# One pipeline over all expert blocks, with the expert numbers packed into integers

## What was changed

The 23 blocks run as one pipeline. The shared down projection's first half stands before the last ranks instead of behind block 0; VectorE makes the second table in pieces between the first blocks, and does the first half of the shared hidden values earlier. A small matmul multiplies the table's expert numbers by powers of 16 and so packs six of them into one integer; TensorE reads four such integers (one for the first five blocks, three for the others) and takes the numbers out by shifts and masks. SyncE reads the places of a set ahead of its gathers. In the diff, a line that is only "..." marks what is left out.

```diff
+DIGITS = 6
+PACKS = (BLOCKS - EARLY + DIGITS - 1) // DIGITS
...
-        before_sb = sb("before_sb", [P, P])
+        before_sb = sb("before_sb", [P, P + PACKS])
...
+        packed = [sb(f"packed{i}", [1, PACKS], I32) for i in range(2)]
...
+        pack_at = proj_bank["k"][0:1, 424:424 + PACKS]
...
-            for n in range(BLOCKS):
+            def find(n):
                 late = n >= EARLY
-                if n == 0 or n == EARLY:
-                    sp.wait_ge(table_ready, 1 + late)
-                    for done, batches in zip(scattered, (SEEN, B - SEEN)[:1 + late]):
-                        sp.wait_ge(done, 16 * batches * TOP_K)
+                row = n - EARLY * late
+                return sp.value_load(table[late][row:row + 1, 0:1]).with_bounds(min_val=0, max_val=CANDIDATES)
+
+            def gather(n, c):
                 if n >= IN_FLIGHT:
                     sp.wait_ge(y_out[n % IN_FLIGHT], 16 * (n // IN_FLIGHT))
-                row = n - EARLY * late
-                c = sp.value_load(table[late][row:row + 1, 0:1], min_val=0, max_val=CANDIDATES)
                 sp.dma_start(xg[n % IN_FLIGHT][:], xs[bass.ds(c * P, P), :]).then_inc(in_xg[n % IN_FLIGHT], 16)
+
+            sp.wait_ge(table_ready, 1)
+            found = [find(n) for n in range(EARLY)]
+            sp.wait_ge(scattered[0], 16 * SEEN * TOP_K)
+            for n in range(EARLY):
+                gather(n, found[n])
+            sp.wait_ge(table_ready, 2)
+            found += [find(n) for n in range(EARLY, IN_FLIGHT)]
+            sp.wait_ge(scattered[1], 16 * (B - SEEN) * TOP_K)
+            for n in range(EARLY, IN_FLIGHT):
+                gather(n, found[n])
+            for n in range(IN_FLIGHT, BLOCKS):
+                gather(n, find(n))
...
                 if r == LAST:
-                    pe.wait_ge(k_free, PROJ_USES * PAIRS)
+                    pe.wait_ge(packed_ready, 1)
                 elif r:
...
+            def pack_experts(late):
+                pe.wait_ge(table_step, 6 * (late + 1))
+                if late:
+                    pe.wait_ge(counts_read, 2)
+                else:
+                    pe.wait_ge(k_free, PROJ_USES * PAIRS)
+                pe.matmul(pack_at, table_f[late][:, 1:2], before_sb[:, P:], start=True, stop=True).then_inc(pack_done, 1)
+
+            def load_experts(late, pack):
+                pe.wait_ge(packed_ready, late + 1)
+                value = pe.value_load(packed[late][0:1, pack:pack + 1]).with_bounds(min_val=0, max_val=16 ** DIGITS - 1)
+                first, end = (EARLY + DIGITS * pack, min(EARLY + DIGITS * (pack + 1), BLOCKS)) if late else (0, EARLY)
+                for n in range(first, end):
+                    experts[n] = ((value >> 4 * (n - first)) & 15).with_bounds(min_val=0, max_val=E_ROUTED)
+
             last = PAIRS - 1
...
             logits(3)
+            pack_experts(0)
             gate_up(0, 1)
+            experts = {}
+            load_experts(0, 0)
             x2_transposes(LAST)
             pe.wait_ge(ez_ready, 4)
             ranks(3)
             logits(LAST)
-
-            def block_expert(n):
-                late = n >= EARLY
-                row = n - EARLY * late
-                return pe.value_load(table[late][row:row + 1, 1:2], min_val=0, max_val=E_ROUTED)
...
-            def blocks(first, end):
-
-                experts = {first: block_expert(first)}
-                block_transpose(first)
-                block_transpose(first + 1)
-                block_gate_up(first, experts[first])
-                experts[first + 1] = block_expert(first + 1)
-                for n in range(first, end):
-                    if n + 2 < end:
-                        block_transpose(n + 2)
-                    if n + 1 < end:
-                        block_gate_up(n + 1, experts[n + 1])
-                    if n + 2 < end:
-                        experts[n + 2] = block_expert(n + 2)
-                    if n == BLOCKS - 1:
-                        pe.wait_ge(xglo_ready, BLOCKS)
-                        gate_up(1, 0)
-                    if n > first:
-                        block_down(n - 1, experts.pop(n - 1))
-                    elif not first:
-                        pe.wait_ge(in_down, 16)
-                        down_step(0)
-                    block_hidden_transpose(n)
-                    if n == BLOCKS - 1:
-                        pe.wait_ge(hid_ready, BLOCKS)
-                        gate_up(1, 1)
-                block_down(end - 1, experts[end - 1])
-
+            block_transpose(0)
+            block_transpose(1)
+            pe.wait_ge(in_down, 16)
+            down_step(0)
             pe.wait_ge(ez_ready, LAST + 1)
             ranks(LAST)
-            pe.wait_ge(table_ready, 1)
-            blocks(0, EARLY)
-            pe.wait_ge(table_ready, 2)
-            blocks(EARLY, BLOCKS)
+            block_gate_up(0, experts[0])
+            for n in range(BLOCKS):
+                if n + 2 < BLOCKS:
+                    block_transpose(n + 2)
+                if n + 1 < BLOCKS:
+                    block_gate_up(n + 1, experts[n + 1])
+                else:
+                    pe.wait_ge(xglo_ready, BLOCKS)
+                    gate_up(1, 0)
+                if n == 1:
+                    pack_experts(1)
+                if n >= 2 and n < 2 + PACKS:
+                    load_experts(1, n - 2)
+                if n:
+                    block_down(n - 1, experts.pop(n - 1))
+                block_hidden_transpose(n)
+            pe.wait_ge(hid_ready, BLOCKS)
+            gate_up(1, 1)
+            block_down(BLOCKS - 1, experts[BLOCKS - 1])
             pe.wait_ge(counts_read, 2)
...
                     dve.tensor_tensor(exists[:], exists[:], early[:], ALU.subtract).then_inc(table_step, 1)
+                    yield
                 else:
...
                 dve.tensor_tensor_scan(upto[:], present[:], none[:], 0.0, ALU.add, ALU.add).then_inc(table_step, 1)
+                yield
                 dve.wait_ge(table_step, n + 2)
                 dve.tensor_scalar(below[:], upto[:], partition_f[:], None, ALU.is_le).then_inc(table_step, 1)
+                yield
                 if not late:
                     dve.scalar_tensor_tensor(early[:], upto[:], float(EARLY), full[:], ALU.is_le, ALU.mult).then_inc(table_step, 1)
+                    yield
                 else:
                     dve.memset(carrier[:, 0:1], 0.0).then_inc(table_step, 1)
                 dve.wait_ge(table_step, n + 4)
                 dve.tensor_reduce(table_f[late][:, 0:1], below[:], AX, ALU.add).then_inc(table_step, 1)
+                yield
                 dve.tensor_reduce(table_f[late][:, 1:2], below[:].rearrange(by_expert, e=E_ROUTED)[:, :, ROWS - 1], AX,
                                   ALU.add).then_inc(table_step, 1)
                 dve.wait_ge(table_step, n + 6)
                 dve.tensor_copy(table[late][:], table_f[late][:]).then_inc(table_ready, 1)
+                yield
+                dve.wait_ge(pack_done, late + 1)
+                dve.tensor_copy(packed[late][:], pack_at).then_inc(packed_ready, 1)
...
             finish(norm)
+            gate_hidden(0)
             copy_o(15, 3)
             x2_lo(3)
-            finish(first_table)
+            run(first_table, 5)
             add_attention(B - 1, use + 1)
             norm = norm2_steps(B - 1, use + 1)
             run(norm, 2)
+            finish(first_table)
             choice = choose_steps(3)
...
             place(3)
-            gate_hidden(0)
-            finish(choose_steps(LAST))
-            finish(weight_steps(LAST))
+            gate_hidden(1)
...
-            def blocks(first, end):
-
-                block_lo(first)
-                block_lo(first + 1)
-                if not first:
-                    place(LAST)
-                    gate_hidden(1)
-                block_hidden(first)
-                for n in range(first, end):
-                    if n > first:
-                        block_hidT(n - 1)
-                    if n + 2 < end:
-                        block_lo(n + 2)
-                    if n + 1 < end:
-                        block_hidden(n + 1)
-                    if n == 0:
-                        add_shared(0)
-                        finish(table_steps(1))
-                    if n == BLOCKS - 1:
-                        hidden(0)
-                block_hidT(end - 1)
-
-            blocks(0, EARLY)
-            blocks(EARLY, BLOCKS)
+            choice = choose_steps(LAST)
+            run(choice, 2)
+            block_lo(0)
+            run(choice, 1)
+            block_lo(1)
+            finish(choice)
+            finish(weight_steps(LAST))
+            place(LAST)
+            last_table = table_steps(1)
+            run(last_table, 1)
+            add_shared(0)
+            run(last_table, 2)
+            block_hidden(0)
+            for n in range(BLOCKS):
+                if n:
+                    block_hidT(n - 1)
+                if not n:
```

(47 more changed lines are left out.)

## The program it belongs to

```python
x = x + tanh(g_xattn[0]) * attention(layernorm(x), ctx, mask, Wq, Wk, Wv, Wo, 16)
x = x + tanh(g_ffn[0]) * ffn(layernorm(x))
# ffn(x), t = 1024 tokens, h = 128, i = 256, e = 8:
shared = (silu(x @ shared_gate.T) * (x @ shared_up.T)) @ shared_down.T
probs = sigmoid(x @ router_w.T + routing_bias)
scores, indices = top_k(probs, 2)
scores = scores / sum(scores)
w = zeros(t, 8); w[token, indices] += scores
g = silu(einsum('th,ehi->tei', x, gate_w))
u = einsum('th,ehi->tei', x, up_w)
combined = einsum('tei,eih,te->th', g * u, down_w, w)
return shared + combined
```

## Baseline

| | |
|---|---|
| median of three runs | 203.15 us (202.46 to 203.49) |
| the profiled execution: its own time | 202.81 us |
| its span in the profile | 201.0 us |
| TensorE busy | 169.8 us, 84% of the span |
| VectorE / GpSimd / ScalarE busy | 132.7 / 111.1 / 107.4 us |
| mean granted TensorE clock | 0.95 |
| chain that ended last, TensorE / VectorE / issue / DMA | 61% / 13% / 8% / 6% |

### One profiled run, no edit

One profiled execution on the slowest core, in us unless ns is written; L12 is line 12 of the kernel. 1 busy time (PEld: TensorE's weight loads), 2 busy tenths in 40 slices (PEclk: granted clock), 3 DMA queues, 4 the chain that ended last, 5 costly groups with the idle time before them and its releaser, 6 DMA issues.

```text
span 201.0 us, 4721 instructions
## 1 busy us (share of the span) xinstructions
PE 169.8 (84%) x1400; PEld 142.2 (71%) x1400; DVE 132.7 (66%) x609; ACT 107.4 (53%) x399; POOL 111.1 (55%) x146
## 2 busy tenths in 40 slices
PE   7997797999998999989999988728677999999510
PEld 7775586988898987889978776626555876778410
DVE  2686997559795867767577876675652566663325
ACT  4648898178774586790686853115242555554200
POOL 5278888727978168754068765643053265555300
PEclk9999999999999999996999999975997899999985
DMA  6999972700000000010000000131033012221063
GB/s 166 297 391 408 398 276 82 286 0 16 2 3 13 2 3 28 17 40 0 3 0 18 13 29 17 40 81 40 0 81 85 27 47 69 52 66 34 6 184 130
DMA packets 10984, 17.35 MB, mean 86 GB/s; under 512 B 1947, under 2 KB 6817, under 8 KB 10832
## 3 DMA queue, kind: packets, MB, share of 16 engines
q1 hardware_dynamic: 9072, 14.02, 20.5%
q0 software_dynamic: 1312, 2.25, 3.6%
q10 hardware_dynamic: 576, 0.79, 1.1%
HBM read 9.99 MB, written 7.51 MB: 87 GB/s over the span
## 4 chain that ended last, share of the span: by engine, by line
PE 61%; DVE 13%; issue 8%; DMA 6%; ACT 4%; POOL 4%; SPq 2%; POOLq 0%; DVEq 0%; ACTq 0%
PE misc L383 8%; PE o_bank L372 7%; PE pt L618 7%; PE s_even L347 5%; PE pt L357 4%; DMA wv_raw<-wvT 3%; PE proj_q L304 3%; DVE probs L900 2%; ACT probs L687 2%; PE pt L607 2%; PE proj_k L304 2%; DMA probs<-ys 2%; PE proj_q L305 2%; PE proj_q L306 2%; PE proj_k L306 2%
## 5 line engine op out<-in xcount | busy, mean ns | idle before, releaser
L687 ACT ACTIVATE probs<-probs,negmax 128x128 f32<-128x128 f32 x128 | 49.9, 392 | 9.5 <-DVE negmax L900 9.5
L1286 POOL TENSOR_TENSOR probs<-probs,rinv 128x512 f32<-128x512 f32 x32 | 33.2, 1049 | 28.5 <-DVE rinv L914 28.3
L1391 POOL DMA_INDIRECT ys<-probsT,xg x23 | 22.6, 984 | 28.0 <-ACT probsT L819 16.5
L687 ACT ACTIVATION_READ_ACCUMULATOR probs<-probs,negmax 128x1 f32 x128 | 24.2, 189 | 0.0
L347 PE MATMUL s_even<-kT,qT 64*128 64x128 f32 x128 | 18.3, 283 | 3.1 <-issue 3.0
L1316 POOL DMA_INDIRECT xs<-xrow,slot x16 | 16.3, 1020 | 8.3 <-DVE slot L1006 4.3
L900 DVE CUSTOM_DVE_ANT_0 probs<-s_even,mask 128x128 f32<-128x128 f32 x64 | 17.9, 280 | 4.5 <-issue 4.5
L618 PEld LDWEIGHTS pt<-down_sb,v 128*128 128x128 f32 x92 | 12.1, 190 | 11.0 <-issue 10.7
L347 PEld LDWEIGHTS s_even<-kT,qT 64*128 64x128 f32 x128 | 15.4, 187 | 5.4 <-issue 4.7
L618 PE MATMUL pt<-down_sb,v 128*128 x92 | 16.1, 297 | 3.6 <-DVE v L1209 2.3
L383 PE MATMUL misc<-wo_sb,oT 128*128 128x128 f32 x128 | 17.8, 297 | 1.1 <-DVE oT L922 1.1
(11 more groups left out here) (268 smaller groups left out, 453.7 us busy)
## 6 DMA issues: line engine op xcount, KB each, us to landing
xs<-pad SPq DMA_DIRECT2D x5, 858.0 KB, 5.5
xg<-xs SPq DMA_DIRECT2D x23, 66.0 KB
down_sb<-down SPq DMA_DIRECT2D x1, 1152.0 KB, 9.0
gu_raw<-gu SPq DMA_DIRECT2D x3, 256.0 KB, 6.3
wk_raw<-wkT SPq DMA_DIRECT2D x2, 256.0 KB, 4.1
wq_raw<-wqT SPq DMA_DIRECT2D x2, 256.0 KB, 5.0
mask<-mask SPq DMA_DIRECT2D x8, 64.0 KB, 2.1
wv_raw<-wvT SPq DMA_DIRECT2D x2, 256.0 KB, 6.4
```

Of the source, the lines that this page charges most:

```text
L687: e = act.activation(probs[:, r, l, :], probs[:, r, l, :], ACT.Exp, bias=negmax[:, r, l:l + 1], scale=-1.0, accum_out=rowsum[:, r, l:l + 1])
L1286: pool.tensor_tensor(quad, quad, rinv[:, r, 4 * u:4 * u + 4].unsqueeze(2).to_broadcast([P, 4, P]), ALU.mult).then_inc(norm_done, 1)
L1391: pool.indirect_dma_start(out=ys, out_offset=bass.IndirectOffsetOnAxis(ap=xg[n % IN_FLIGHT][:, P:P + 1].bitcast(U32), axis=0), in_=y_sb[n ...
```

## A guess before measuring

TensorE was taken to set the pace of the expert blocks: 8.2 us goes, 2.0 for block 5's stall, 1.0 for the down projection and 0.5 for gate work and reads come in, some 4.7 us less: 198.4 us, range 195.2 to 200.8.

## On the chip

Faster: a run takes 4.7% less time than it did.

| | before | after |
|---|---|---|
| median of ten runs each | 204.05 us (202.46 to 206.99) | 194.76 us (192.32 to 197.77) |
| the profiled execution: its own time | 202.81 us | 194.88 us |
| its span | 201.0 us | 193.0 us |
| TensorE busy, share of the span | 84% | 87% |

The ratio is 0.9531, with a 95% interval from 0.9475 to 0.9588, which is 9.6 us of 204.05. It leaves out executions in a slower state, over 1.5% above the fastest of the same kernel; the medians hold all runs.

A forecast was written before the change was run, and what follows sets the result against it.

The forecast's parts named there:

- The read of an expert number hides behind matmuls, so packing gains nothing in the steady part: TensorE once the pipeline is full: each block's number read hides behind its matmuls, so packing gains nothing there.
- 8.2 us above the steady pace between block 0 and 8 would go: TensorE, block 0 to 8: 21.05 us where eight blocks at 1.61 need 12.9; the 8.2 us above that goes.
- Block 5 would stall for 2.0 us because the scatter comes late: Block 5 in the single pipeline: its rows come about 2 us after TensorE wants them, the scatter being the limit.
- The down projection in front would cost 1.0 us and gate work and reads 0.5: Costs coming in: 1.0 us for the down projection ahead of block 0, 0.5 for gate work and register reads with shifts.
- The steady part would not change: Blocks in the full pipeline: one starts every 1.61 us without idle time, and packing gains nothing there.
- The prediction's way to no gain: Scatter 2 us later, lower clock after block 5's stall another 2, four exposed reads at 0.5 each: ends at about 203.5 us.

## Review

### Why the gain was larger than predicted

The kernel became 9.3 us faster by the medians (204.05 to 194.76 us), ratio 0.9531 with an interval from 0.9475 to 0.9588, where 4.7 us less was predicted and the range ended at 195.2 us. The main cause is that TensorE no longer waits at two places: at the drain and refill between the two sets of blocks, and for the second table, of the late blocks' places and experts, which VectorE made in one piece ahead of work that TensorE was waiting for. With the seam alone put back, blocks 4 to 8 took 9.63 us in place of 6.57, so it is worth 3.06 us; the kernel's four runs took 195.95 to 199.70 us. With the table made in one piece again, behind the shared sum, block 2 to 3 took 3.74 us in place of 1.83, so the two are worth 1.91 us, and the kernel took 197.21 us. Together these make 5.0 of the 8.0 us between the two profiled executions.

- **The read of an expert number hides behind matmuls, so packing gains nothing in the steady part: not so in the traces.** With one number read per block in the single pipeline the kernel took 194.39 us, the same within its interval. But the usual step from block to block, stops left out, was 1.629 to 1.633 us in the three traces with a read per block and 1.566 to 1.569 in the five with packed numbers. Over 14 blocks this makes 0.9 us, where the predicted sum had nothing.
- **8.2 us above the steady pace between block 0 and 8 would go: nearly right.** Before, these blocks took 21.05 us; after, 13.41, which is 0.5 above eight steps of 1.61. So 7.6 us went. Between block 4 and 8 it is 4.47: the seam's waits are 3.06, the lower clock behind the seam 0.73 (in the kernel before with spare matmuls in the seam's waits, where the clock was whole, blocks 4 to 8 took 10.31 us in place of 11.04), and 0.68 was not taken apart. Between block 0 and 4 it is 3.17: 0.69 from block 0 to 1, which ran at the lower clock before and not after; 1.45 from block 1 to 2, where the down projection of 1.98 us stood; 1.70 from block 2 to 3 by the table and the sum; less 0.67 from block 3 to 4, where block 5's rows are waited for.
- **Block 5 would stall for 2.0 us because the scatter comes late: the step that failed most.** The weight load of block 5's transpose waited 0.35 us for the gather, the transpose came 0.27 us later than usual (0.49 us behind the hidden values' transpose, in place of 0.22), and the step from block 3 to 4 took 2.16 us, 0.6 more than the usual one. The mechanism was near: by the trace the last of the rows scattered to HBM landed at 141.96 us and SyncE's reads of three places ended at 142.00, so the two let the gather go within 0.04 us of each other. With the seam put back the scatter was the later one, by 0.05 us (143.66 against 143.61). It is the size that was wrong. Block 5's rows landed 6.40 us after block 0's first matmul, and at the usual distance TensorE would have taken them 6.17 us after it. No row was given from which the 2.0 was worked out. The chain of waits of the changed kernel, with the three reads, the gather and block 5's transpose:

```profile
141.00 0.41 SPq L287
...
141.44 0.27 SPq L287
...
141.73 0.27 SPq L287
...
142.18 1.79 DMA xg<-xs
...
144.01 0.33 PE misc L616
```

- **The down projection in front would cost 1.0 us and gate work and reads 0.5: together twice what was measured.** The last ranks did come 2.8 us later (134.64 to 137.42), and the last scatter's first issue 0.93 later (137.47 to 138.40), as estimated. But block 0 started only 0.73 us later, 0.25 of which was there before the down projection. The diff also puts the transposes of blocks 0 and 1 ahead of the down projection, so block 0 follows the last ranks by 0.15 us in place of 2.20. The gate work did leave a wait: TensorE stood 0.74 us ahead of the down projection until VectorE had done the second half of that work, at 133.78 us. The place of the down projection mattered little in all: with it back behind block 0, block 0 came at 135.58 and block 4 at 144.22 us against 144.41, and the kernel took 194.81 us.
- **The steady part would not change: missed by 1.1 us.** Blocks 8 to 22 took 23.81 us before and 22.68 after. The shorter step with packed numbers makes 0.9 of it; the rest is in stops. Across the eight traces the stretch varies from 22.41 (the seam put back) to 24.84 us (the kernel before with spare matmuls), by stops of 0.2 to 1.3 us, one near block 15 in all but the trace with a read per block in the single pipeline. Beside one in the kernel before stands a wait of 0.30 us for a gather, beside the one in the changed kernel a wait of 0.46 for VectorE's copy of the transposed hidden values. What makes them stays open.

In the sum: 7.64 of the 8.2 us went; 0.73 came in front; 1.13 was gained further on; the end added 0.04. That is 8.0 us less. The predicted sum kept back 2.0 for the stall, and 1.5 in front, and held nothing for the late blocks. The other 1.3 us up to the medians' difference are between executions: the profiled execution of the kernel before took 202.81 us, where its ten runs have a median of 204.05. The prediction's way to no gain (2 us more for a later scatter, 2 at the lower clock behind the stall, four exposed reads at 0.5) adds to 198.4 and makes 204.4, or 203.9 if the 0.5 already in the sum is left out, and not 203.5. The granted clock behind the stall was 1.00, from 144 to 157 us.

The Trainium skill ("Perfetto Trace Analysis", section "Optimizing Scalar/DVE Operations") states that where VectorE isn't saturated but causes bubbles on other engines, breaking up its instructions may let work complete sooner. This case agrees for a run of short operations, though no single instruction was broken up: VectorE was busy for 68% of the span, and making the table in pieces, and the shared sum earlier, instead of both in one go ahead of the copy of block 0's hidden values is worth 1.91 us.

The Trainium skill ("DMA: Bandwidth & Descriptors", section "Latency and other measured facts") gives about 600 ns as the floor of a `tensor_load`. The TENSOR_LOAD instructions that read the places here measured 0.41, 0.27 and 0.27 us one after another in the chain, and the measurement decides.

### What to carry to other kernels

When a pipeline is split only because a second set of indices comes late, look for where the indices are made before paying for a drain and refill: made in small pieces between the first blocks, they came nearly in time here, and the seam and the wait for them gave 5 us in 203. Before a stall is put into a sum, work out from rows both when the data come and when the engine asks for them: a delay in front can move both, as here, where the scatter landed 0.79 us later (141.17 to 141.96) and block 0 started 0.73 later. A short read that shows no idle time can still cost in every step; it took the mean step of several traces to see 0.065 us of 1.6, which the kernel's times did not show. Spare matmuls in the waits of the seam bought nothing that the kernel's time showed, at a ratio of 0.9978 (0.9936 to 1.0020).

### What was not expected of the hardware

The granted clock falls at different places from execution to execution of nearly the same program. Ahead of block 0 the shared down projection took 3.65 us in the changed kernel's trace and 2.02 us in the one that reads a number per block, which stood at a granted clock of 1.00 there; the windows of the two, changed kernel first:

```profile
133.00:138.00 5.00, 4.26 (x26) 4.04 (x25) 2.44 (x15) 1.83 (x4) 1.80 (x2) 0.66 0.13 39
```

```profile
133.00:138.00 5.00, 4.94 (x33) 3.77 (x34) 4.03 (x22) 2.09 (x5) 2.76 (x3) 1.00 0.12 41
```

TensorE had much the same waits ahead of it: 0.62, 0.88 and 0.74 us in the changed kernel, 0.98, 0.88 and 0.74 in the other. The ten runs of the changed kernel spread over 5.4 us, so a difference of 2 us between two single executions says little here, and gains were read from stretches of equal work in the traces.
